# First tiles' loads, the last norm, the last sums and the last stores are put in another order

**Trace summary.** The page is one execution under the profiler, slowest core; times in us unless marked ns, Lnnn a source line. Parts: engine busy times, 40 slices in busy tenths (PEclk is TensorE's granted clock), DMA queues, the critical chain, the costliest instruction groups (busy, mean ns, idle before and its releaser), DMA issues.

```text
span 278.4 us, 6283 instructions
## 1 busy us (share of the span) xinstructions
PE 241.9 (87%) x1558; PEld 201.6 (72%) x1558; DVE 185.9 (67%) x786; ACT 157.1 (56%) x365; POOL 171.0 (61%) x212
## 2 busy tenths in 40 slices
PE   7787989999999999887999999999997999978440
PEld 7565667867677777655899999999995999867210
DVE  3968796887777886846665665566556999830460
ACT  2316676675758586645665666666564577750041
POOL 3532157876867667676777776666655788873120
PEclk9979999999999999999999999999999999999675
DMA  6995011212121213375333333333227934211912
GB/s 185 345 382 101 20 48 61 66 49 69 59 66 50 76 39 108 92 182 132 105 88 100 96 101 88 81 93 93 68 75 228 265 100 124 87 34 37 267 38 75
DMA packets 42658, 30.43 MB, mean 109 GB/s; under 512 B 4824, under 2 KB 39262, under 8 KB 42624
## 3 DMA queue, kind: packets, MB, share of 16 engines
q1 hardware_dynamic: 36496, 20.77, 27.4%
q0 software_dynamic: 4544, 8.47, 9.3%
q10 hardware_dynamic: 1584, 0.79, 1.1%
HBM read 15.35 MB, written 13.47 MB: 104 GB/s over the span
## 4 chain that ended last, share of the span: by engine, by line
PE 22%; issue 12%; POOL 11%; DMA 6%; DVE 2%; ACT 2%; SPq 1%; POOLq 1%; ACTq 0%; DVEq 0%
POOL ys_dram L422 10%; PE bank L1232 6%; DMA rows<-ys_dram 4%; PE bank L1140 3%; PE bank L1141 3%; PE bank L1142 3%; PE bank L1221 3%; DMA ys_dram<-ysb,xin 2%; PE bank L1119 2%; PE bank L1260 1%; POOL rstd L354 1%; DMA xin<-xs_dram 1%; PE bank L1104 1%; ACT rows L461 1%; DVE ysb L867 1%
## 5 line engine op out<-in xcount | busy, mean ns | idle before, releaser
L422 POOL DMA_INDIRECT ys_dram<-ysb,xin x78 | 77.5, 993 | 33.1 <-issue 26.9
L370 POOL DMA_INDIRECT xs_dram<-rows,pos x64 | 65.2, 1019 | 29.1 <-issue 17.8
L861 DVE TENSOR_TENSOR hid_r<-bank,silu_r 128x256 f32<-128x256 f32 x78 | 32.9, 422 | 33.9 <-ACT silu_r L515 33.5
L1232 PEld LDWEIGHTS bank<-w_raw,hT 128*128 128x128 f32 x312 | 46.6, 190 | 8.1 <-issue 1.4
L1232 PE MATMUL bank<-w_raw,hT 128*128 x312 | 47.5, 274 | 1.0 <-DVE ysb L867 1.0
L354 POOL TENSOR_TENSOR rstd<-vareps,neg_half 128x4 f32<-128x4 f32 x24 | 24.7, 1032 | 37.0 <-DVE vareps L567 17.2
L515 ACT ACTIVATE silu_r<-bank 128x256 f32<-128x256 f32 x78 | 29.8, 382 | 17.8 <-PE bank L1142 17.8
L446 ACT ACTIVATE hT<-bank 128x256 f32<-128x256 f32 x78 | 29.9, 384 | 15.4 <-PE bank L1221 15.1
L1140 PE MATMUL bank<-w_hi,xt_hi 128*128 x78 | 37.5, 480 | 1.0 <-DVE xt_lo L756 0.8
L1221 PE MATMUL bank<-ident,hid_r 128*128 128x128 f32 x156 | 29.9, 274 | 1.8 <-DVE hid_r L861 1.8
L1141 PE MATMUL bank<-w_hi,xt_lo 128*128 x78 | 30.8, 395 | 0.0
(11 more groups left out here) (162 smaller groups left out, 488.5 us busy)
## 6 DMA issues: line engine op xcount, KB each, us to landing
xin<-xs_dram SPq DMA_DIRECT2D x78, 65.0 KB, 1.9
w_raw<-experts_in SPq DMA_DIRECT2D x9, 384.0 KB, 7.0
rows<-ys_dram SPq DMA_DIRECT2D x13, 256.0 KB, 4.6
x_all<-x_in SPq DMA_DIRECT2D x8, 256.0 KB, 5.3
rows<-rows SPq DMA_DIRECT2D x8, 256.0 KB, 2.7
out<-x_all SPq DMA_DIRECT2D x7, 256.0 KB
ys_dram<-ysb,xin POOLq DMA_INDIRECT x78, 2.3
xs_dram<-pad_rows SPq DMA_DIRECT2D x16, 65.0 KB
```

Source lines behind the costliest of these rows:

```text
L370: pool.indirect_dma_start(xs_dram[group_of(a)][:, :], bass.IndirectOffsetOnAxis(pos[a % 2][:, c, k:k + 1], 0), rows[k][:, g, :], None).the ...
L422: pool.indirect_dma_start(ys_dram[:, :], bass.IndirectOffsetOnAxis(xin[j % XR][:, IDX:IDX + 1].bitcast(U32), 0), ysb[j % YR][:, :], None, ...
L861: dve.tensor_tensor(hid_r[j % 2][:, :], r_gu[j % 3][:, H:GU], silu_r[j % 2][:, :], ALU.mult).then_inc(rhid_done, 1)
L1232: last = pe.matmul(r_y[j % 2][:, 0:D], hT[j % 3][:, h * P:(h + 1) * P], wd, start=h == 0, stop=h == HH - 1)
```

**Timings so far.**

| what | value |
|---|---|
| median of 3 runs | 279.05 us (276.75 to 279.57) |
| profiled execution | 280.09 us, span 278.4 us |
| TensorE busy | 241.9 us (87%) |
| VectorE, ScalarE, GpSimd busy | 185.9, 157.1, 171.0 us |
| granted TensorE clock, 249 to 256 us | 1.00 |
| granted TensorE clock, 261 to 268 us | 0.57 |
| TensorE busy, 154 to 204 us | 50.00 of 50.00 us |

**Reference program.**

```python
x = L0_attn_x
x = _layernorm(x + attn(x, ...))          # x_all -> rows
logits = x @ w_router.T                   # 8 experts
topw, topi = top_k(softmax(logits), 2);  topw = topw / sum(topw)
shared = (silu(x @ sg.T) * (x @ su.T)) @ sd.T
eo[e] = (silu(x @ Wg[e].T) * (x @ Wu[e].T)) @ Wd[e].T
routed = sum over the two chosen e of topw * eo[e]
out = _layernorm(x + routed + shared)
```

**Change tried.** The last batch's second copy is issued behind the loads of the first four tiles, not ahead of them. The first group's last norm begins two tiles later (`LAST_AT`). VectorE sums batches 5 and 6 from two loaded halves, and TensorE only batch 7, after 96 unread products in place of 30. All five stores of the first group's batches stand ahead of the loads of batches 5 to 7; before, two of them stood behind.

```diff
@@ -214,14 +214,16 @@
 
         half_done, part_done, res3_done, st3_done, mv3_done = sem("half_done"), sem("part_done"), sem("res3_done"), sem("st3_done"), sem("mv3_done")
         ve3_done, rstd3_done, nb3_done, out_ready = sem("ve3_done"), sem("rstd3_done"), sem("nb3_done"), sem("out_ready")
-        out_stored, half_loaded, half_ready = sem("out_stored"), sem("half_loaded"), sem("half_ready")
+        out_stored, half_ready = sem("out_stored"), sem("half_ready")
+        half_loaded = {b: sem(f"half_loaded{b}") for b in GROUPS[1][:-1]}
 
         block = ctx.enter_context(nc.Block())
         PERIODS = B + 2
         assert max(CAP) // P * (E - 1) <= 256 and FIRST + 2 <= B
         PAIRS = -(-NT // 2)
-        LAST_AT = GT[0] + 7
-        WARM = 30
+        LAST_AT = GT[0] + 9
+        AHEAD = 4
+        WARM = 96
 
         def ok(a):
             return 0 <= a < B
@@ -285,7 +287,7 @@
 
             def load_results(b):
                 for k in range(K if b in GROUPS[0] else 1):
-                    done = half_loaded if b == FIRST else batch_loaded[b]
+                    done = half_loaded[b] if b in half_loaded else batch_loaded[b]
                     sp.dma_start(y_in[k][:, b, :, :], ys_view[k, b]).then_inc(done, 16)
 
             def results_landed(n):
@@ -296,41 +298,52 @@
                 sp.wait_ge(out_ready, C * (b + 1))
                 sp.dma_start(out_view[b], out_sb[:, b, :, :]).then_inc(out_stored, 16)
 
-            for a in range(B):
+            def second_copy(a):
                 sp.wait_ge(x1_done, C * (a + 1))
                 if a >= 2:
                     sp.wait_ge(twin_done[a % 2], 16 * (a // 2))
                 g = slice(a * C, (a + 1) * C)
                 sp.dma_start(rows[1][:, g, 0:D], rows[0][:, g, 0:D]).then_inc(twin_done[a % 2], 16)
 
+            first_rows = {}
+
+            def load_tile(j):
+                q, n = place(j)
+                if n % PACK == 0:
+                    _, first_rows[q] = nc.values_load_multi_w_load_instructions(
+                        table[q][1:2, n:min(n + PACK, GT[q])], engines=[SP], min_val=0, max_val=E * CAP[q] + (SPARE - 1) * P,
+                        skip_runtime_bounds_check_because="a region's start and a tile's number in it, both made here")
+                if j >= XR:
+                    sp.wait_ge(y_stored[(j - XR) % YR], 16 * ((j - XR) // YR + 1))
+                sp.dma_start(xin[j % XR][:, :], xs_dram[q][bass.ds(first_rows[q][n % PACK], P), :])\
+                    .then_inc(xin_loaded[j // 2 % (XR // 2)], 16)
+
+            for a in range(B - 1):
+                second_copy(a)
                 if a == GROUPS[0][-1] + 2:
                     store_pads(0)
-
             rows_landed(0)
-            for j in range(NT):
-                q, n = place(j)
+
+            for j in range(AHEAD):
+                load_tile(j)
+            second_copy(B - 1)
+            for j in range(AHEAD, NT):
                 if j == XR:
                     store_pads(1)
                 if j == GT[0]:
                     rows_landed(1)
-                if n % PACK == 0:
-                    _, at = nc.values_load_multi_w_load_instructions(
-                        table[q][1:2, n:min(n + PACK, GT[q])], engines=[SP], min_val=0, max_val=E * CAP[q] + (SPARE - 1) * P,
-                        skip_runtime_bounds_check_because="a region's start and a tile's number in it, both made here")
-                if j >= XR:
-                    sp.wait_ge(y_stored[(j - XR) % YR], 16 * ((j - XR) // YR + 1))
-                sp.dma_start(xin[j % XR][:, :], xs_dram[q][bass.ds(at[n % PACK], P), :]).then_inc(xin_loaded[j // 2 % (XR // 2)], 16)
+                load_tile(j)
                 if j - GT[0] - XR == 0:
                     results_landed(GT[0])
                 if j - GT[0] - XR in GROUPS[0]:
                     load_results(j - GT[0] - XR)
 
-            for b in GROUPS[0][:-2]:
+            for b in GROUPS[0]:
                 store_out(b)
             results_landed(NT)
             for b in GROUPS[1]:
                 load_results(b)
-            for b in range(FIRST - 2, B - 1):
+            for b in GROUPS[1][:-1]:
                 store_out(b)
             H1, H2 = slice(0, C // 2), slice(C // 2, C)
             sp.wait_ge(half_ready, C // 2)
@@ -869,8 +882,8 @@
 
             def half_sum(b):
                 g = slice(b * C, (b + 1) * C)
-                if b == FIRST:
-                    dve.wait_ge(half_loaded, 16)
+                if b in half_loaded:
+                    dve.wait_ge(half_loaded[b], 16)
                 else:
                     dve.wait_ge(batch_loaded[b], 16 + 16 * K)
                 dve.wait_ge(base_done, b + 1)
@@ -878,15 +891,15 @@
 
             def whole_sum(b):
                 g = slice(b * C, (b + 1) * C)
-                if b == FIRST:
+                if b in half_loaded:
                     dve.wait_ge(batch_loaded[b], 32)
                 dve.wait_ge(half_done, b + 1)
                 dve.tensor_tensor(base[:, g, :], base[:, g, :], y_in[1][:, b, :, :], ALU.add).then_inc(res3_done, 1)
 
             def whole_sum_pe(b):
                 g = slice(b * C, (b + 1) * C)
-                dve.wait_ge(part_done, b - FIRST)
-                dve.tensor_tensor(base[:, g, :], banks[b - FIRST][:, :].rearrange("p (c d) -> p c d", c=C), base[:, g, :], ALU.add)\
+                dve.wait_ge(part_done, 1)
+                dve.tensor_tensor(base[:, g, :], banks[0][:, :].rearrange("p (c d) -> p c d", c=C), base[:, g, :], ALU.add)\
                    .then_inc(res3_done, 1)
 
             def last_stats(b):
@@ -937,7 +950,7 @@
                     last_bias(b)
 
             for b in GROUPS[1]:
-                if b == FIRST:
+                if b < B - 1:
                     half_sum(b)
                     whole_sum(b)
                 else:
@@ -1250,16 +1263,14 @@
                     turn_hidden(j - 1)
 
 
-
             pe.wait_ge(ysb_done, NT)
             for _ in range(WARM):
                 pe.matmul(banks[7][:, 0:P], ident[:, :], ident[:, :], start=True, stop=True)
-            for b in GROUPS[1][1:]:
-                pe.wait_ge(batch_loaded[b], 16 + 16 * K)
-                for k in range(K):
-                    last = pe.matmul(banks[b - FIRST][:, :].rearrange("p (c d) -> p c d", c=C), ident[:, :], y_in[k][:, b, :, :],
-                                     start=k == 0, stop=k == K - 1)
-                last.then_inc(part_done, 1)
+            pe.wait_ge(batch_loaded[B - 1], 16 + 16 * K)
+            for k in range(K):
+                last = pe.matmul(banks[0][:, :].rearrange("p (c d) -> p c d", c=C), ident[:, :], y_in[k][:, B - 1, :, :],
+                                 start=k == 0, stop=k == K - 1)
+            last.then_inc(part_done, 1)
 
 
 def kernel(**inputs):
```

**Estimate beforehand.** TensorE's order of work was taken to decide the end: products until 270.3 us, plus 1.7, start VectorE's last sum at 272.1 instead of 267.71, 4.4 us later, less something for undercounted gains: 282.8 us, range 280.5 to 284.6.

**Effect.** Change in run time: +2.4%.

The kernel is slower: 284.19 us, median of 4 runs (282.84 to 286.75), against 277.9 us (276.26 to 279.57) for the kernel before beside it. The ratio is 1.0237, 95% interval 1.0133 to 1.0341. The profiled execution took 286.75 us, with a span of 285.0 us.

What follows compares the result with a forecast made beforehand.

Steps and rivals of the forecast that it cites:

- The main cause: End of the kernel: 96 unread products end near 270.3 us, nine microseconds after the data, holding VectorE's last sum to 272.1.
- The size of the slowdown: Whole kernel: 4.4 us later, less something for undercounted gains, giving 282.8 us; chance of slower by over 1% 0.73.
- The length of the products: TensorE's warm-up ahead of the last batch's sum: 96 products take 22.3 us at the same clock as 30 in 6.96.
- What set their start: TensorE's warm-up starts with the last weighted tile, behind the last of five inverse roots: about 248 us instead of 249.19.
- The middle's gain: First batch of results, awaited by VectorE 2.76 us and TensorE 1.79 us: GpSimd keeps only its stall loss, 1.4 us.
- the last loads start about 2.5 us earlier: End of the routed part: it ends about 2.5 us earlier and the last loads start by as much earlier.
- the moved stores shorten them: Last loads: stores moved ahead shorten them a little more; VectorE would be ready for the last batch near 262 us.
- The front's gain: Front of the kernel: first tiles' loads land before TensorE asks, saving 1.1 us of its 1.14 us wait.

**Why the prediction was right.**

- **The main cause is the number of unread products on TensorE.** The forecast was that 96 of them would end long after the data had come, and that the last batch's sum, queued behind them on the same engine, would hold up the end. So it was: VectorE idled 10.43 us for that sum. With the number put back to 30 and all else of the change kept, the kernel took 276.13 us, a ratio of 0.9868, and that wait was 1.49 us; with 96 in the kernel before and nothing else changed it took 287.08 us, a ratio of 1.03. The products ended at 272.61 us, about 10.7 us behind the data; this is an estimate from the loads' issue at 254.29 us and the 7.66 us that the last batch took from issue to use with 30 products. Nine were forecast.
- **The size of the slowdown was forecast too small.** 282.8 us were forecast and 284.19 us measured, but the forecast stood on a kernel before of 279.05 us, so it was a slowdown of 3.75 us; beside the kernel after, the kernel before took 277.9 us, and the slowdown was 6.29 us. That the two times lie within 1.4 us of each other is in part luck.
- **The length of the products was a little too small.** The forecast took 22.3 us, worked out from 60 records in 6.96 us "at the same clock". They took 24.25 us, since the granted clock stood at half when they began and was 0.66 on the mean of the first seven microseconds counted from 249 us. At full clock, in the run with the last norm two tiles earlier, the same 192 records took 21.70 us. So the clock cost about 2.55 us in the profiled run. That run is the longest of four and its granted clock over the whole span the lowest (0.963, against 0.975 to 0.98 in the others), so the others may have lost less.
- **What set their start was seen rightly.** They were said to start near 248 us, behind the last inverse root; they started at 248.36, the root having ended at 247.84. TensorE idled 3.34 us ahead of them. Moving the last norm later caused that: its last root now stands ahead of the last tile on VectorE. With the norm put back, the idle time was 0.45 us. Counted from the same scatter in the middle, the products then began 1.10 us later but ran at full clock, and the last sum came 1.45 us sooner; the times of the two kernels, 283.8 and 284.19 us, are not told apart.
- **The middle's gain was undersized.** The forecast was that GpSimd, whose scatters run back to back there, would keep only its own lost time from the stall, 1.4 us; no row gave that figure. It kept 2.03 us (the last scatter at 250.67 us in place of 252.70). This is GpSimd's own loss: before, it stood idle 2.39 us ahead of the stalled tile's scatter, where the scatters on either side have 0.30 us, and those 2.09 us are gone.
- **The step that failed, without harm to the time, is that the last loads start about 2.5 us earlier and that the moved stores shorten them.** They were issued 0.75 us earlier (254.29 against 255.04). The store of batch 4 was issued 0.55 us ahead of the last scatter, whose landing it delayed: the loads followed that scatter's start by 3.62 us, against 2.34 us before. With the two stores put behind the loads again (and 30 products) it was 2.33 us. The Trainium skill (DMA: Bandwidth & Descriptors, "Issuing engines are not separate DMA queues") says that transfers of all issuing engines interleave on the same DMA engines; the measured delay of a scatter issued by GpSimd behind a store issued by SyncE, 1.28 us, agrees. With the same store issued 3.1 us ahead of the scatter the loads followed after 2.32 us. With 96 products none of this showed in the time, since VectorE waited for TensorE anyway. But of the 1.75 us that the loads fell short of their forecast, 1.28 us are this delay and 0.47 us the scatter's own (2.03 us in place of 2.5), and so VectorE was ready at 263.94 us rather than near the 262 that were forecast. Nor were the loads shorter: VectorE's first sum followed their issue by 3.71 us, against 3.62 before.
- **The front's gain was nearly there.** 1.1 us were forecast, and TensorE's wait for the first tiles fell by 0.83 us, from 1.14 to 0.31. The loads now wait for the padding rows' stores, as this line of the waits of the DMA queues in the kernel after shows (waiting queue and line, what it waited for, us in total, times, longest):

```profile
SPq L286 <- DMA xs_dram<-pad_rows: 3.4, 1, 3.4
```

In the profiled run the gain was used up by a front that came 0.82 us later (the same product of the shared expert's weights at 111.83 us in place of 111.01), with a granted clock of 0.94 in place of 0.97 over the first 60 us.

The gains, then, are real and the products hide them: without the extra products the rest of the change is worth 1.3% (276.13 us, ratio 0.9868, interval 0.9784 to 0.9952). How that divides between the front, the middle and the sums moved to VectorE was not measured apart.

**What to carry to other kernels.**

Filler on an engine that takes its work in the order of the program, as TensorE did here, must end before the data that it bridges to: work out its length from a measured row and set it against the arrival, not against the wait that one wants kept warm. Here a kept clock is worth about 1.5 to 1.9 us on the last sum (1.88 us at full clock, against 3.41 and 3.78 us with 30 products), while 66 more products take about 14.9 us at full clock (an estimate, 21.70 us times 66/96). No number of products between 30 and 96 was run, so whether some of them would pay is open. And a 256 KB store issued 0.55 us ahead of the last small scatter delayed what waits for the scatter by 1.28 us; stores behind the loads cost nothing that showed.

**What was unexpected of the hardware.**

The same idle time of TensorE ahead of the products, 3.34 us, met the clock differently. In the kernel after TensorE's last real product ended at 245.02 us, and the clock was at half, which is 1.2 of its 2.4 GHz, when the unread products began at 248.36; with 30 products and the stores as before it stayed full. (With 30 products and the stores ahead it was at half again, and 60 records took 9.87 us in place of 6.96.) From the windows view, first the kernel after:

```profile
246.00:248.00 2.00, 0.00 (x0) 0.00 (x0) 0.13 (x2) 0.00 (x0) 1.83 (x2) 0.73 0.51 136
248.00:250.00 2.00, 1.64 (x7) 1.64 (x8) 0.31 (x2) 1.65 (x4) 1.67 (x2) 0.50 0.01 0
```

And the one with 30 products and the stores as before:

```profile
246.00:248.00 2.00, 1.72 (x15) 1.72 (x16) 0.22 (x1) 1.64 (x4) 1.70 (x2) 1.00 0.05 8
```

The kernel before with 96 products fell to half clock too, from 248 to 250 us, although its longest pause there was 0.97 us; the kernel after with the norm put back, with the same sparse end of the tiles, kept its clock. First the former, then the latter:

```profile
248.00:250.00 2.00, 2.00 (x11) 2.00 (x11) 0.00 (x0) 0.00 (x0) 1.39 (x3) 0.50 0.05 9
```

```profile
248.00:250.00 2.00, 2.00 (x20) 2.00 (x20) 0.00 (x0) 0.00 (x0) 1.39 (x3) 1.00 0.20 49
```

The Trainium skill (TensorE: Matmul & The Clock Gate, Part 1) says that the moment of the change shifts from run to run, since the chip's monitor keeps a time of its own. That like pauses met the clock differently agrees with it; no run here shows the cause, and why the clock fell where no pause was longer than 0.97 us stays open. So a sum that counts on the clock after a pause needs a range: here 21.70 to 24.25 us for the same 192 records.
